# Expert tiles of a mixture layer: plain 128-row transfers from SyncE in place of GpSimd's gathers, in a decoder layer that is planned anew

## The chip, the cores and the metric

The kernel runs on one core of one Trainium2 chip. The metric is the device time of one execution in microseconds (us), of which the median over the runs is shown. Beside it stands one profiled execution, with a trace of every instruction.

## The reference

The input is x, 8 sequences (the kernel's batches b = 0 to 7) of 112 tokens of 256 numbers, and for each a context of 375 rows of 256 with a mask.

```python
x = x + attention(layernorm(x))            # 16 heads of 16
x = x + cross(layernorm(x), ctx, mask)     # 16 heads of 16, keys and values from ctx
x = x + ffn(x)

def ffn(h):
    xr = rms_norm(h) * norm_w
    rw, sel = top_k(softmax(xr @ Wg.T), 2)      # 2 of 8 experts for each token
    rw = rw / rw.sum(-1, keepdims=True)
    xe = rows of xr sorted by (sequence, expert)
    k, v, f = xe @ Wk[e].T, xe @ Wv[e].T, xe @ Wf[e].T      # weights of expert e
    q = swish(xe @ Wq.T); k = swish(k); g = log_sigmoid(f) / 8; slot = 1 - exp(g)
    o = gated slot attention over each (sequence, expert): 4 heads, 64 slots
    return rms_norm(sum of rw * o over a token's 2 experts) @ Wo.T
```

What matters here is xe: the rows of all sequences that chose one expert have to come together, to be multiplied by that expert's weights.

## The kernel before

The work is cut into stages, such as one head group's scores or one tile's projection. A planner in the kernel file (class `Plan`, lines 142 to 483) puts them in one static order for each of five engines: T is PE (TensorE), V is VectorE (DVE), A is ScalarE (ACT), P is GpSimd (POOL), S is SyncE (SP, which only issues transfers). Each stage is declared by `add` with the stages that it waits for, an estimated cost (`COST`, line 52) and a due time; `run` then takes, stage by stage, the one that is ready and most urgent. `BIAS` (line 96) shifts the due time of each kind of stage, `SLACK` (line 116) is a tolerance for each engine, and `LANDS` (line 145) says how long a kind of transfer is taken to be under way. Each engine then issues its stages in that order, one after the other, with waits on semaphores. An instruction that waits holds everything behind it on its engine.

The first two thirds of the span are the two attentions, batch by batch. The stages of this part that come up below:

- `stats`: VectorE computes mean and variance of a batch's 112 rows, GpSimd adds eps (line 1732 ahead of the third norm, line 1734 ahead of the first two) and raises to the power -1/2 (line 1736).
- `xn` and `y` on VectorE (lines 1176 and 1271): the rows normalized by these statistics, xn ahead of an attention (twice for a batch) and y ahead of the experts. Each is one tensor_scalar of 112 x 256.
- `fold` on GpSimd (line 1756): the experts' weights wm times norm_w, 16 pieces of 128 x 768. `mkb` (line 1761) makes the mask of a batch.
- `scatter` on GpSimd (line 1775): the rows y of a batch are written to the DRAM buffer xs_d by two indirect transfers, each token once for each of its two experts, at the row numbers idu (VectorE, line 1327). In xs_d the rows of an expert lie one behind the other.

The experts' rows are worked on in 21 tiles of 128 rows. They come in three lists, `LISTS = ((6, 3), (7, 2), (8, 16))`: three tiles can start when 6 batches are scattered, two when 7 are, and 16 when all 8 are. For each list PE's stage `idx` (line 969) multiplies a one-hot matrix by constants, and VectorE's stage `lg` (lines 1350 and 1351) casts two tables from it: idg, the 128 row numbers of each tile, and eti, the offset of its expert's weights. PE loads the offsets into registers (`regs` for the first two tiles of a list, line 979, and line 997 for the others).

For tile t the stages are: `gx` (GpSimd, line 1791), the indirect transfer that gathers its 128 rows from xs_d into one of RX = 4 buffers xs, by the row numbers in idg; `x` (PE, line 817), two transposes; `pkf` and `pvx` (PE, line 814), the matmuls by the weights that its register names; `sp` and `sig` (ScalarE) and `ls` (VectorE, lines 1422 and 1425) and `kk` (line 1428), which put the result into one of RD = 2 buffers kd; and `kd` (SyncE, line 798), the store of 128 x 768 to kd_d. So ls of tile t waits for the store of tile t - 2 to have landed, and pkf of tile t for ls of tile t - 2. The rows come back by gathers `gk` (GpSimd, line 1829) for the scan of each batch.

`W` on GpSimd (lines 1807 and 1810) makes a matrix of 0 and 1 for each batch that PE uses to sort the batch's rows (matmuls "ps<-W,yq" in the profile). The first W is preceded by a memset of hz (line 1797). The product "ps<-dlt,oneb" is PE's stage `pb`.

The gather before (lines 1783 to 1793):

```python
if t == 0:
    e.wait_ge(l_zero, 16 * NB)
if t == GT0[g]:                       # the first tile of a list
    e.wait_ge(v_li, 6 * g + 6)        # its tables
    for i in range(RY):               # every scatter of its batches has landed
        e.wait_ge(d_sc[i], 32 * len(range(i, LISTS[g][0], RY)))
if t >= RX:
    e.wait_ge(t_xT, t - RX + 1)       # the buffer is free
e.indirect_dma_start(
    out=xs[:, t % RX, :], out_offset=None, in_=xs_d.ap(),
    in_offset=bass.IndirectOffsetOnAxis(ap=idg[:, t:t + 1], axis=0)).then_inc(d_xs[t % RX], 16)
```

Of the kernel before, what the change touches and what calls it, by code (L numbers as in the profile page):

```python
# [94 lines left out]
BIAS = {
    "T": {"G": -1680, "R": -2914, "Sc": -2756, "Ss": -3946, "at": -597, "cb": 4000, "cnt": -133, "combine0": 3761,
          "cross_q": 442, "fT": 2577, "fo": 2378, "idx": 19, "inf": 3592, "kTx": -3661, "logits": -205, "nrm0": 871,
          "nrm1": 914, "okx0": -1258, "okx1": -3906, "onT0": 778, "onT1": -441, "oproj0": 2693, "oproj1": 125,
          "ovx1": -294, "pb": -12, "pkf": 310, "pvc": 53, "pvs": -1075, "pvx": 342, "qTx": -373, "qgT": -3984,
          "qk": -1221, "regs": 70, "siT": 201, "sta": -27, "stx": 2022, "tm": -152, "tpc": -251, "tqs": -1364,  # L100
# [1823 lines left out]
```

## Time and profile before

| what | us |
|---|---|
| median of 3 runs | 424.67 |
| the runs | 427.0, 424.67, 424.45 |
| the profiled execution's own time | 425.68 |
| its span in the profile | 423.9 |
| busy: PE, VectorE, ScalarE, GpSimd | 396.6, 306.1, 288.5, 154.1 |

The span is the time from the first to the last instruction that the profile shows. PE's busy time is that of its matmuls, transposes among them (a transpose is a matmul with the identity). The granted clock is the share of TensorE's full speed that the chip allows in a stretch. Rows that name a releaser (`[1.86 <-DMA xs<-xs_d,idg]`) say how long the engine stood idle ahead of the row and what ended it.

### The profile page before, as it was taken

To read this page: it belongs to the slowest core of one execution; us is meant where nothing else is said; L and a number is where in the kernel's file an instruction comes from. 1 tells how busy PE (TensorE), PEld (TensorE's weight loads), DVE (VectorE), ACT (ScalarE), POOL (GpSimd) and SP (SyncE) were. 2 spreads that over 40 slices of the span, in tenths; PEclk is the share of its full clock that TensorE was granted. 3 is DMA by queue.
4 is the path that set the end of the run, shared out by engine and by line. 5 is a ranking of instruction groups with operands and counts; after the bars stand their busy time and mean duration, and the time that the engine had idled before them with its cause. 6 is when DMAs were issued, how large, how long until landed. Compare 5 with 4: busy or idle time off the path is not lost.

```text
span 423.9 us, 11266 instructions
## 1 busy us (share of the span) xinstructions
PE 396.6 (94%) x3867; PEld 297.2 (70%) x3867; DVE 306.1 (72%) x988; ACT 288.5 (68%) x782; POOL 154.1 (36%) x214
## 2 busy tenths in 40 slices
PE   7888999999899799999999895999899999999995
PEld 5766687878667578777677554556567888878884
DVE  3777788688779587787685886597365867798662
ACT  4123677969579189699998674677878755568642
POOL 4502323030246153433006587485203443424220
PEclk9998999999989699999999999999999999999999
DMA  7949555345344221121101144335525222031201
GB/s 205 172 131 335 202 172 169 118 122 171 102 129 160 76 54 42 39 75 49 42 5 56 48 142 154 111 113 162 189 80 210 67 66 78 23 90 46 67 17 39
DMA packets 21190, 45.87 MB, mean 108 GB/s; under 512 B 2792, under 2 KB 12104, under 8 KB 21136
## 3 DMA queue, kind: packets, MB, share of 16 engines
q1 hardware_dynamic: 17680, 33.84, 25.9%
q0 software_dynamic: 3056, 10.10, 8.4%
q10 hardware_dynamic: 400, 1.22, 0.9%
q8 instruction: 33, 0.54, 0.5%
q14 instruction: 21, 0.17, 0.1%
HBM read 26.80 MB, written 18.35 MB: 107 GB/s over the span
## 4 chain that ended last, share of the span: by engine, by line
PE 68%; DVE 10%; POOL 6%; DMA 6%; issue 5%; ACT 3%; SPq 1%; POOLq 0%; DVEq 0%; ACTq 0%
PE ps L814 49%; PE ps L817 19%; POOL xs_d L1775 2%; DMA kd_d<-kd 2%; DMA xbo<-in_x 2%; POOL Wb L1807 2%; DVE y L1271 1%; DVE sc L1238 1%; DMA xs<-xs_d,idg 1%; DMA kv<-kd_d,idk 1%; POOL xs L1791 1%; POOL st L1736 1%; ACT u L1636 1%; ACT u L1634 1%; DVE nms L1245 1%
## 5 line engine op out<-in xcount | busy, mean ns | idle before, releaser
L1571 ACT ACTIVATE sc<-sc,nm 112x375 f32<-112x375 f32 x128 | 74.3, 610 | 1.6 <-DVE nm L1238 1.4
L1238 DVE CUSTOM_DVE_ANT_0 sc<-ps,mkb 112x375 f32<-112x375 f32 x128 | 64.6, 541 | 12.5 <-PE ps L814 12.5
L814 PE MATMUL ps<-wm,xsT 128*128 x168 | 62.0, 506 | 1.0 <-DVE kd L1425 0.6
L817 PE MATMUL ps<-cst,sc 112*125 112x112 f32 x384 | 55.7, 282 | 1.0 <-ACT pT L1579 0.5
L1579 ACT ACTIVATE pT<-ps 125x448 f32<-125x448 f32 x96 | 51.3, 545 | 6.9 <-PE ps L817 6.6
L817 PEld LDWEIGHTS ps<-cst,sc 112*125 112x125 f32 x384 | 47.4, 188 | 12.0 <-issue 7.7
L814 PEld LDWEIGHTS ps<-wm,xsT 128*128 128x128 f32 x168 | 30.3, 194 | 22.0 <-issue 19.8
L1565 ACT ACTIVATE pT<-ps 112x448 f32<-112x448 f32 x32 | 17.1, 544 | 36.5 <-PE ps L817 32.5
L1245 DVE TENSOR_REDUCE nms<-ps 112x2 f32<-112x224 f32 x64 | 22.4, 382 | 12.2 <-PE ps L814 12.1
L814 PE MATMUL ps<-cxT,cqT 32*112 32x375 f32 x256 | 29.5, 530 | 0.4 <-DVE nm L1238 0.4
L1836 POOL TENSOR_TENSOR qg<-okb,dc 112x256 f32<-112x256 f32 x16 | 11.8, 740 | 41.0 <-ACT okb L1677 40.9
L1791 POOL DMA_INDIRECT xs<-xs_d,idg x21 | 20.7, 986 | 15.2 <-PE ps L817 9.8
L1775 POOL DMA_INDIRECT xs_d<-y,idu x16 | 15.8, 989 | 28.0 <-DVE idu L1327 24.5
L814 PE MATMUL ps<-pT,cxp 125*32 125x112 f32 x768 | 25.6, 267 | 0.0
L1677 ACT ACTIVATE okb<-okb,sm 112x64 f32<-112x64 f32 x64 | 21.4, 341 | 5.1 <-DVE sm L1474 4.9
L1422 DVE SCALAR_TENSOR_TENSOR kd<-ps,u 128x512 f32<-128x512 f32 x21 | 14.4, 685 | 14.1 <-ACT u L1638 8.2
L1829 POOL DMA_INDIRECT kv<-kd_d,idk x16 | 15.4, 963 | 19.5 <-PE ps L814 12.3
L1223 DVE TENSOR_TENSOR scs<-ps,nms 112x448 f32<-112x448 f32 x32 | 19.9, 622 | 2.7 <-PE ps L817 0.2
L1634 ACT ACTIVATE u<-ps 128x512 f32<-128x512 f32 x21 | 12.5, 595 | 13.6 <-PE ps L814 13.3
L817 PE MATMUL ps<-cst,scs 112*112 112x112 f32 x128 | 19.5, 286 | 2.1 <-DVE scs L1223 2.0
L814 PEld LDWEIGHTS ps<-pT,cxp 125*32 125x32 f32 x768 | 17.7, 111 | 5.3 <-issue 2.4
L1732 POOL TENSOR_SCALAR st<-st 112x1 f32<-112x1 f32 x8 | 1.5, 192 | 52.4 <-DVE st L1169 52.2
(236 smaller groups left out, 969.9 us busy)
## 6 DMA issues: line engine op xcount, KB each, us to landing
kd_d<-kd SPq DMA_DIRECT2D x21, 384.0 KB, 2.8
xs_d<-xs SPq DMA_DIRECT2D x8, 896.0 KB, 5.0
wm<-in_wmoe SPq DMA_DIRECT2D x8, 768.0 KB, 5.1
cxp<-in_ctx SPq DMA_DIRECT2D x8, 420.4 KB
cxT<-in_ctxT SPq DMA_DIRECT2D x32, 93.8 KB, 3.4
mki<-in_mask SPq DMA_DIRECT2D x8, 164.1 KB, 5.6
out<-xbo SPq DMA_DIRECT2D x8, 112.0 KB, 1.9
cst<-in_consts ACTq DMA_DIRECT2D x1, 634.0 KB, 9.5
```

The lines of the kernel that those rows point to most:

```text
L814: return e.matmul(o, l, r, start=start, stop=stop)
L817: return e.transpose(o, i, ident[0:n, 0:n])
L1223: e.tensor_tensor(scs[:, i, :, :].rearrange("p (a g) n -> p a g n", a=2), ps[0:S, b0:b1 + 1:b1 - b0, 0:2 * S].rearrange("p a (g n) -> p a ...
L1238: e.tensor_tensor_reduce(sc[:, m % RS, j, :], ps[0:S, bk, 0:NK], mkb[:, b % 2, :], 1.0, 3e38, ALU.add, ALU.min, nm[:, m % RS, j:j + 1]).th ...
L1245: e.tensor_reduce(nms[:, m % 2, 2 * j:2 * j + 2], ps[0:S, bk, 0:2 * S].rearrange("p (g n) -> p g n", g=2), axis=X, op=ALU.max).then_inc(v_ ...
L1565: e.activation(pT[0:S, n % RP, 4 * S * i:4 * S * i + 4 * S], ps[0:S, slot["tq", u_, i][0], 0:4 * S], ACT.Exp).then_inc(a_xp, 1)
L1571: e.activation(sc[:, n % RS, j, :], sc[:, n % RS, j, :], ACT.Exp, bias=nm[:, n % RS, j:j + 1], scale=-1.0).then_inc(a_ex, 1)
L1579: e.activation(pT[:, n % RP, 4 * S * i:4 * S * i + 4 * S], ps[0:KC, slot["tp", u_, i][0], 0:4 * S], ACT.Copy).then_inc(a_cp, 1)
L1634: e.activation(u[:, r, :], ps[:, slot["pkf", t][0], 0:512], ACT.Abs).then_inc(a_sp, 1)
L1677: last = e.activation(w, w, ACT.Exp, bias=s4[:, h:h + 1], accum_out=s4[:, 4 + h:5 + h])
L1775: e.indirect_dma_start(out=xs_d.ap(), out_offset=bass.IndirectOffsetOnAxis(ap=idu[:, k, b:b + 1], axis=0), in_=y[:, b % RY, :], in_offset= ...
L1791: e.indirect_dma_start(out=xs[:, t % RX, :], out_offset=None, in_=xs_d.ap(), in_offset=bass.IndirectOffsetOnAxis(ap=idg[:, t:t + 1], axis= ...
```

## The change

The gather of a tile moves from GpSimd to SyncE and becomes a plain transfer. Since the rows of an expert lie one behind the other in xs_d, a tile is 128 consecutive rows and only the number of the first is wanted. SyncE loads it from the table eti into a register and issues a transfer from xs_d at that row. The waits ahead of it are those of the gather before. The table idg goes. eti gets a second row, PE's idx gives one partition in place of 128, and VectorE's lg is one cast in place of two.

```diff
+            first = e.alloc_register("first_row")
...
+                elif what == "gx":
+                    g = TG[t]
+                    if t == 0:
+                        e.wait_ge(l_zero, 16 * NB)
+                    if t == GT0[g]:
+                        e.wait_ge(v_li, 6 * g + 6)
+                        for i in range(RY):
+                            e.wait_ge(d_sc[i], 32 * len(range(i, LISTS[g][0], RY)))
+                    if t >= RX:
+                        e.wait_ge(t_xT, t - RX + 1)
+                    e.load(first, eti[0:1, 0, t:t + 1])
+                    row = e.snap(first, min_val=0, max_val=NE * CAP - 128)
+                    e.dma_start(xs[:, t % RX, :], xs_d[bass.ds(row, 128), :]).then_inc(d_xs[t % RX], 16)
...
-                    mm(ps[:, bk, 0:GNT[b]], cst[0:NQ, C_VA:C_VA + 128], m)
+                    mm(ps[0:1, bk, 0:GNT[b]], cst[0:NQ, C_VA:C_VA + 1], m)
...
-                    e.tensor_copy(idg[:, GT0[b]:GT0[b] + GNT[b]], ps[:, k0, 0:GNT[b]]).then_inc(v_li, 1)
-                    e.tensor_copy(eti[:, GT0[b]:GT0[b] + GNT[b]], ps[0:1, k0, GNT[b]:2 * GNT[b]]).then_inc(v_li, 1)
+                    e.tensor_copy(eti[:, :, GT0[b]:GT0[b] + GNT[b]], cols(k0, 2, GNT[b], 1)).then_inc(v_li, 2)
...
-                    if what == "gx":
...
-                        e.indirect_dma_start(
-                            out=xs[:, t % RX, :], out_offset=None, in_=xs_d.ap(),
-                            in_offset=bass.IndirectOffsetOnAxis(ap=idg[:, t:t + 1], axis=0)).then_inc(d_xs[t % RX], 16)
```

The planner learns of it (gx is now a stage of S with cost 0.5 and is taken to land in 2.7 us in place of 3.2). Five other costs are changed too, every entry of BIAS is new, and so is SLACK. With that the whole order is another, on all engines.

```diff
-        add("P", ("gx", t), 1.0, r - 80, [("T", ("x", t - RX)), ("V", ("lg", g))] + moved)
+        add("S", ("gx", t), 0.5, r - 80, [("T", ("x", t - RX)), ("V", ("lg", g))] + moved)
...
-SLACK = {"T": 0.0, "V": 0.05, "A": 0.0, "P": 0.94, "S": 0.0}
+SLACK = {"T": 0.15, "V": 0.06, "A": 0.07, "P": 2.2, "S": 0.0}
```

In the rows of an order below, a row is a line of the kernel, an operation and what it writes and reads, with a count where it repeats. Some lines have moved by 3 to 16 between the two files.

GpSimd from the memset of hz on, before. "Wb" twice and "W" are one stage W, "DMA xs" a gather, "DMA xs_d" the scatter of batch 7:

```order
L1797 MEMSET hz 128x1024
L1807 TENSOR_SCALAR Wb<-cst,pos 112x224 x2
L1810 TENSOR_TENSOR W<-Wb 112x224
L1791 DMA xs<-xs_d,idg 128x256 x2
L1807 TENSOR_SCALAR Wb<-cst,pos 112x224 x2
L1810 TENSOR_TENSOR W<-Wb 112x224
L1807 TENSOR_SCALAR Wb<-cst,pos 112x224 x2
L1810 TENSOR_TENSOR W<-Wb 112x224
L1775 DMA xs_d<-y,idu 7168x256 x2
L1807 TENSOR_SCALAR Wb<-cst,pos 112x224 x2
L1810 TENSOR_TENSOR W<-Wb 112x224
L1791 DMA xs<-xs_d,idg 128x256 x8
```

The same place in the order of after:

```order
L1799 MEMSET hz 128x1024
L1809 TENSOR_SCALAR Wb<-cst,pos 112x224 x2
L1812 TENSOR_TENSOR W<-Wb 112x224
L1809 TENSOR_SCALAR Wb<-cst,pos 112x224 x2
L1812 TENSOR_TENSOR W<-Wb 112x224
L1809 TENSOR_SCALAR Wb<-cst,pos 112x224 x2
L1812 TENSOR_TENSOR W<-Wb 112x224
L1790 DMA xs_d<-y,idu 7168x256 x2
L1809 TENSOR_SCALAR Wb<-cst,pos 112x224 x2
L1812 TENSOR_TENSOR W<-Wb 112x224
```

The two gathers (tiles 3 and 4) that stood between the first two W are gone, and so are the eight behind the scatter. Three W in one run stand ahead of the scatter as before.

PE around `idx` of the last list, before. "ps<-oh,cst" is idx, a pair of "ps<-wm,xsT 128x512" is the pkf of one tile (tile 3 above, tile 4 below), and ISA rows compute a register's value:

```order
L814 MATMUL ps<-lst,cst 56x1
L992 ISA
L814 MATMUL ps<-wm,xsT 128x512
L992 ISA
L814 MATMUL ps<-wm,xsT 128x512
L814 MATMUL ps<-oh,cst 128x16
L814 MATMUL ps<-oh,cst 1x16
L992 ISA
L814 MATMUL ps<-wm,xsT 128x512
L992 ISA
L814 MATMUL ps<-wm,xsT 128x512
```

And after:

```order
L830 MATMUL ps<-lst,cst 56x1
L830 MATMUL ps<-W,yq 128x224 x2
L1008 ISA
L830 MATMUL ps<-wm,xsT 128x512
L1008 ISA
L830 MATMUL ps<-wm,xsT 128x512
L1008 ISA
L830 MATMUL ps<-wm,xsT 128x512
L1008 ISA
L830 MATMUL ps<-wm,xsT 128x512
L830 MATMUL ps<-oh,cst 1x16 x2
```

idx stands behind the pkf of both tiles. Its product is 1 partition where it was 128. Further on, `pb` (ps<-dlt,oneb), which stood ahead of the transposes of tiles 5 and 6, stands between them.

GpSimd around the statistics of batch 2, before. Line 1732 is the statistic ahead of y, line 1734 one ahead of xn, and "wm" the folds:

```order
L1732 TENSOR_SCALAR st<-st 112x1
L1736 TENSOR_TENSOR st<-st,epow 112x1
L1756 TENSOR_SCALAR wm<-wm,bqk 128x768 x4
L1761 TENSOR_SCALAR mkb<-mki 112x375
L1734 TENSOR_SCALAR st<-st 112x1
L1736 TENSOR_TENSOR st<-st,epow 112x1
L1768 TENSOR_TENSOR xbo<-x1,rw_sb 112x256
L1756 TENSOR_SCALAR wm<-wm,bqk 128x768 x3
```

And after, where the lines are 1747, 1749 and 1771. The first statistic is that of batch 2:

```order
L1747 TENSOR_SCALAR st<-st 112x1
L1751 TENSOR_TENSOR st<-st,epow 112x1
L1749 TENSOR_SCALAR st<-st 112x1
L1751 TENSOR_TENSOR st<-st,epow 112x1
L1771 TENSOR_SCALAR wm<-wm,bqk 128x768
L1783 TENSOR_TENSOR xbo<-x1,rw_sb 112x256
L1771 TENSOR_SCALAR wm<-wm,bqk 128x768 x2
L1776 TENSOR_SCALAR mkb<-mki 112x375
L1771 TENSOR_SCALAR wm<-wm,bqk 128x768
L1747 TENSOR_SCALAR st<-st 112x1
L1751 TENSOR_TENSOR st<-st,epow 112x1
L1771 TENSOR_SCALAR wm<-wm,bqk 128x768
L1749 TENSOR_SCALAR st<-st 112x1
```

The run of four folds behind the statistic of batch 2 is gone: another small statistic follows it. One fold each now stands directly behind a statistic for xn (once here, once some rows above) and behind that of batch 3 (line 1747, the second). Ahead of that, the two folds behind the statistic of batch 1 stand as they did.

On SyncE the stores of kd stood alone, one after the other. Now the transfers of tiles 0 to 4 come first, then the stores of tiles 0 to 2, the transfers of 5 to 8, the store of 3, the transfer of 9, the store of 4, the transfers of 10 to 12, the stores of 5 and 6, the transfers of 13 and 14, the stores of 7 and 8, and so on by pairs to the end.

## Rows read from the trace of the kernel before

**Rows 1.** Stages: engines' busy time (instructions), granted clock, DMA share, GB/s.
```profile
50.00:100.00 50.00, 49.69 (x645) 38.71 (x644) 40.98 (x137) 39.31 (x90) 12.97 (x23) 1.00 0.51 160
100.00:150.00 50.00, 45.25 (x537) 33.20 (x526) 38.84 (x123) 33.89 (x84) 15.79 (x20) 0.90 0.38 121
...
258.00:264.00 6.00, 1.69 (x7) 1.14 (x7) 3.98 (x9) 1.33 (x4) 3.97 (x6) 0.91 0.66 223
...
sum 424.00, PE 396.60 PEld 297.20 DVE 306.14 ACT 288.54 POOL 154.09; mean PE 33.05 PEld 24.77 DVE 25.51 ACT 24.05 POOL 12.84
```

**Rows 2.** Timeline of PE, 250 to 276 us: start, us, operation, [idle before].
```profile
250.44 1.98 PE L814 MATMUL ps<-wm,xsT 128*128 x4
...
258.05 0.23 PE L814 MATMUL ps<-dlt,oneb 56*112 56x56 bf16 x1
260.14 0.41 PE L817 MATMUL ps<-cst,xs 128*128 128x128 f32 x2 [1.86 <-DMA xs<-xs_d,idg]
262.99 0.66 PE L817 MATMUL ps<-cst,xs 128*128 128x128 f32 x2 [2.45 <-DMA xs<-xs_d,idg]
263.44 5.89 PE L814 MATMUL ps<-wm,xsT 128*128 x12
...
271.41 4.75 PE L814 MATMUL ps<-wm,xsT 128*128 x12
```

**Rows 3.** Timelines of VectorE, GpSimd and PE, 135 to 141 us.
```profile
135.68 3.67 DVE L1271 TENSOR_SCALAR y<-xbo,st 112x256 f32<-112x256 f32 x1 [0.52 <-POOL st L1736]
...
135.64 3.55 POOL L1756 TENSOR_SCALAR wm<-wm,bqk 128x768 f32<-128x768 f32 x4
...
139.49 0.38 PE L817 MATMUL ps<-cst,y 112*128 112x112 f32 x2 [2.46 <-DVE y L1271]
140.91 0.97 PE L814 MATMUL ps<-cmb,idb 112*112 112x224 bf16 x4 [1.04 <-DVE scs L1223]
```

**Rows 4.** Durations of y (line 1271) in ns: least, median, most; first and last start.
```profile
L1271 DVE TENSOR_SCALAR y<-xbo,st x8: 407/413/3670, 91.1 to 240.7; 112x256 f32<-112x256 f32 x8
```

**Rows 5.** Stretches behind that gap, columns as in rows 1.
```profile
140.00:144.00 4.00, 3.08 (x32) 2.34 (x36) 1.53 (x4) 0.45 (x2) 0.00 (x0) 0.50 0.07 9
144.00:148.40 4.40, 4.40 (x42) 2.81 (x35) 2.59 (x9) 1.38 (x4) 0.00 (x0) 0.68 0.45 175
```

**Rows 6.** Timeline of GpSimd, 244 to 259 us.
```profile
244.23 1.07 POOL L1791 DMA_INDIRECT xs<-xs_d,idg  x1 [0.22 <-issue]
...
251.61 1.09 POOL L1775 DMA_INDIRECT xs_d<-y,idu  x1 [0.16 <-issue]
...
257.01 1.06 POOL L1791 DMA_INDIRECT xs<-xs_d,idg  x1 [0.27 <-issue]
258.38 0.97 POOL L1791 DMA_INDIRECT xs<-xs_d,idg  x1 [0.30 <-issue]
```

**Rows 7.** Timeline of VectorE, 249 to 278 us.
```profile
249.34 0.23 DVE L1327 CAST idu<-idf 112x2 int32<-112x2 f32 x1
...
253.15 0.15 DVE L1351 CAST eti<-ps 1x16 int32<-1x16 f32 x1
...
271.63 0.41 DVE L1428 TENSOR_TENSOR kd<-ps,sg 128x256 f32<-128x256 f32 x1
...
277.38 0.68 DVE L1422 SCALAR_TENSOR_TENSOR kd<-ps,u 128x512 f32<-128x512 f32 x1
```

**Rows 8.** DMA issues: the scatters, median us from issue to landing last.
```profile
xs_d<-y,idu POOLq DMA_INDIRECT x16, 2.6
```

**Rows 9.** The stores of kd (line 798): ns least, median, most; landing.
```profile
L798 SPq DMA_DIRECT2D kd_d<-kd x21: 319/320/352, 243.5 to 326.6; - x21
...
DMA to landing us min/median/max: 2.3/2.8/4.4
```

**Rows 10.** Timeline of PE at 32 us.
```profile
32.42 0.59 PE L814 MATMUL ps<-pT,va 112*32 112x112 f32 x16 [1.81 <-issue]
```

**Rows 11.** Waits, longest sums first: us in total, times, longest.
```profile
DVE kd L1422 <- DMA kd_d<-kd: 6.0, 6, 2.9
```

More of the change, by code:

```diff
@@ L92 @@
         "stats1": (0.91, 0.88), "stats2": (0.84, 0.84), "xn0": (0.75, 0.73), "xn1": (0.76, 0.73)},
-    "S": {"zero": (0.45, 0.45), "later": (0.7, 0.7), "kd": (0.35, 0.35), "out": (0.3, 0.3), "ldmask": (0.75, 0.75), "ldctx": (0.35, 0.35), "ldctxT": (1.8, 1.8)},
+    "S": {"gx": (0.5, 0.5), "zero": (0.45, 0.45), "later": (0.7, 0.7), "kd": (0.35, 0.35), "out": (0.3, 0.3), "ldmask": (0.75, 0.75), "ldctx": (0.35, 0.35), "ldctxT": (1.8, 1.8)},
 }
 BIAS = {
[L96 to L100, printed above, removed]
[8 rows of a table removed]
@@ L109 @@
-    "A": {"cpc": -737, "cross_q": 29, "dec": -499, "dre": -57, "es": 1542, "exc": 2002, "fT": -102, "fs": 163,
-          "kTx": -863, "late": 1233, "oTc": -2500, "oTs": -606, "onT0": -1555, "onT1": 15, "ones": 869, "q": -2296,
[3 rows of a table removed]
-    "S": {"kd": 33, "later": -7, "ldctx": 173, "ldctxT": 95, "ldmask": -2, "out": 327},
+    "T": {"G": 487, "R": 371, "Sc": -32, "Ss": -2291, "at": -524, "cb": 1875, "cnt": -421, "combine0": -377,
+          "combine1": 618, "cross_q": 1588, "fT": -597, "fo": 3108, "idx": -316, "inf": 4000, "kTx": -28,
+          "logits": -2133, "nrm0": 256, "nrm1": 1290, "okx1": -3267, "onT0": -400, "onT1": -1559, "oproj0": 1926,
+          "oproj1": 1983, "ovx0": -23, "ovx1": -23, "pb": 67, "pkf": -1992, "pvc": -36, "pvs": 1073, "pvx": 538,
+          "qgT": -3074, "regs": 37, "siT": 621, "stx": 174, "tm": -1667, "tpc": -3102, "tqs": 22, "v": 106,
[9 rows of a table added]
+          "kTx": -322, "late": 340, "oTc": -333, "onT0": -1681, "ones": 63, "q": -1427, "qTx": 25, "qe": 3375,
+          "qgT": -1229, "qx": -218, "rwe": -259, "siT": 660, "sig": 1691, "sp": -144, "x": 1149, "xnT0": 52,
+          "xnT1": -577, "xps": 404, "yT": -531},
@@ L115 @@
+    "P": {"W": 1670, "bq": 90, "fold": -281, "foldq": 388, "gk": 204, "mkb": -2054, "qTf": 267, "qg": 525,
+          "qgf": 337, "scatter": 702, "set": -347, "stats0": -122, "stats1": -1834, "stats2": 1121, "xn0": -642,
+          "xn1": 7},
+    "S": {"gx": 1226, "kd": -44, "later": -1059, "ldctx": -275, "ldctxT": 81, "ldmask": 284, "out": -523, "zero": 65},
 }
-SLACK = {"T": 0.0, "V": 0.05, "A": 0.0, "P": 0.94, "S": 0.0}
+SLACK = {"T": 0.15, "V": 0.06, "A": 0.07, "P": 2.2, "S": 0.0}
 def kind(stage):
@@ L133 @@
 ENDS = {"S": "row", "cross_q": "half", "stx": "wide", "at": "half", "tm": "half", "pv": "column"}
-SWITCH, SHUN = 0.09, 0
+SWITCH, SHUN = 0.09, 0.0
 def modes(stage):
@@ L144 @@
            "VT": 0.146, "VV": 0.0, "PA": 0.1, "PT": 0.15}
-    LANDS = {"later": 8.0, "zero": 8.0, "gx": 3.2, "gk": 3.3, "scatter": 3.0, "kd": 2.5, "ldmask": 4.0, "ldctx": 3.0, "ldctxT": 4.0}
+    LANDS = {"later": 8.0, "zero": 8.0, "gx": 2.7, "gk": 3.3, "scatter": 3.0, "kd": 2.5, "ldmask": 4.0, "ldctx": 3.0, "ldctxT": 4.0}
     BOTH, SELF, CROSS = ("S", "max", "pv", "oT"), ("sb", "tq", "xp"), ("ex", "tp", "cp")
@@ L978, in _ @@
                     e.wait_ge(v_li, 6 * b + 6)
-                    e.load(regs[GT0[b]:GT0[b] + 2], eti[0:1, GT0[b]:GT0[b] + 2])
+                    e.load(regs[GT0[b]:GT0[b] + 2], eti[0:1, 1, GT0[b]:GT0[b] + 2])
                 else:
@@ L996, in _ @@
                         if t + 2 < NT and TG[t + 2] == TG[t]:
-                            e.load(regs[t + 2:t + 3], eti[0:1, t + 2:t + 3])
+                            e.load(regs[t + 2:t + 3], eti[0:1, 1, t + 2:t + 3])
                     elif what == "pvx":
@@ L1780, in _ @@
                     b, j = t // 2, t % 2
-                    if what == "gx":
-                        g = TG[t]
-                        if t == 0:
-                            e.wait_ge(l_zero, 16 * NB)
-                        if t == GT0[g]:
-                            e.wait_ge(v_li, 6 * g + 6)
-                            for i in range(RY):
-                                e.wait_ge(d_sc[i], 32 * len(range(i, LISTS[g][0], RY)))
-                        if t >= RX:
-                            e.wait_ge(t_xT, t - RX + 1)
-                        e.indirect_dma_start(
-                            out=xs[:, t % RX, :], out_offset=None, in_=xs_d.ap(),
-                            in_offset=bass.IndirectOffsetOnAxis(ap=idg[:, t:t + 1], axis=0)).then_inc(d_xs[t % RX], 16)
-                    elif what == "W":
+                    if what == "W":
                         if t == 0:
```

11 lines of the change are left out of this document (5 added, 6 removed), and 26 rows, old and new, of tables (BIAS, COST).

## The prediction

> **What bounds the kernel now.** I read the table of stages first [rows 1]. PE (TensorE) is busy for 396.6 of 424 us and GpSimd, from which the gathers are taken, for 154.1; so a lighter GpSimd is worth nothing by itself, only where PE waits for it. Where PE is full (49.69 of 50 us in 50 to 100, at granted clock 1.00) a new order can gain next to nothing, since PE's own work stays the same but for a few columns. The stages that stand out are 100 to 150 (4.75 us idle, clock 0.90) and 258 to 264 (4.31 of 6 us idle, clock 0.91); the start and the tail, where PE is idle too, hold none of the stages that are edited. Then I read PE's timeline there, which gives each gap and what ended it, and the timelines of the engines that ended it late.
>
> The edited gathers show as a wait of PE: 1.86 and 2.45 us ahead of the transposes of tiles 5 and 6, both ended by the gather's transfer [rows 2]. The clock falls with it: the twelve matmuls behind the gap take 5.89 us, the same twelve of the next pair of tiles 4.75.
>
> The other place is at 135 to 148 us. VectorE's y of batch 2 takes 3.67 us beside four folds of GpSimd that run for 3.55 [rows 3], while the median y takes 0.41 [rows 4]. PE stands idle 2.46 us for y and 1.04 us for VectorE's work queued behind it [rows 3], and then runs at granted clock 0.50 (1.2 of 2.4 GHz) and 0.68 [rows 5].
>
> **The change part by part.** *Gathers off GpSimd.* Of the 21 gathers, two stand in a chain that ends at PE: they go out at 244.23 and one pace of 258.38 - 257.01 = 1.37 us later, ahead of the scatter of batch 7 [rows 6]. The scatter begins at 251.61 though its indices are ready at 249.34 + 0.23 = 249.57 [rows 7]. Wb and W of another tile come behind it, and only then the gathers of tiles 5 and 6, at 257.01 and 258.38. In the new order hz and three tiles' W stand ahead of the scatter with no gather between, so it starts at about 249.7, its second half 1.4 later, and 2.6 us from issue to landing [rows 8] put the rows there at 253.7.
>
> What is late next is the list. The table that the gather reads is cast by 253.15 + 0.15 = 253.30 [rows 7], behind PE's idx. In the new order idx stands behind the pkf of tiles 3 and 4, where it stood behind that of tile 3 alone. One pkf is four matmuls, 1.98 us [rows 2], so the table is there at about 255.2. SyncE then loads the row number and issues the transfer. The trace shows no such pair. The nearest rows: SyncE issues a store in 0.32 us [rows 9], and GpSimd paces its gathers at 1.37. I take 0.9 a tile, between them, since the load adds to an issue of 0.32 and nothing hides it. For the landing the nearest row is the store of kd, 384 KB in 2.3 to 4.4 us, median 2.8 [rows 9]; this transfer has a third of the bytes, and I take 2.5, with 2.3 and 4.4 as ends.
>
> Tile 5 is then issued at about 255.7 and there at 258.2, tile 6 at 259.1. PE comes to tile 5's transposes at 258.05, where dlt stood, which now stands behind them. It waits 0.15, works 0.41 + 0.23, and waits another 0.25. I round this up with half of the clock's loss to 1.0. The old cost was 1.86 + 2.45 + (5.89 - 4.75) = 5.45, so the gain is 4.5. By the slow ends tile 5 is there at 255.2 + 1.05 + 4.4 = 260.65 and tile 6 1.37 later; PE waits 2.6 + 0.7, the clock falls as now, and the gain is 1.0. By the fast ends all 5.45 go.
>
> *SyncE's queue.* From 243.5 us to the outputs SyncE now has nothing but the 21 stores of kd [rows 9]. 21 loads and issues, 21 x 0.9 = 19 us, go between them. They are free unless one holds a store. The gathers of tiles 11 and 12 now stand ahead of the store of tile 5; tile 12's waits for the transposes of tile 8, which PE does ahead of 271.41 [rows 2], so the queue is free by 271.41 + 2 x 0.9 = 273.2. The kk of tile 5 ends at 271.63 + 0.41 = 272.04 [rows 7], so the store is up to 1.2 late. Now it lands at 272.1 + 2.8 = 274.9, and ls of tile 7, which overwrites its buffer, runs at 277.38: a cover of 2.5. I cost it at 0; what it costs without the cover is the third rival.
>
> *Folds against VectorE.* In the new order only small statistics follow those of batch 2 on GpSimd, so y of batch 2 has no fold beside it, and its price goes: 2.46 + 1.04 us idle, and for the clock 3.08 x 0.50 + 4.40 x 0.32 = 3.0 [rows 3, 5], together 6.5. The two folds behind the statistics of batch 1 stay as they are. But at three places one fold now stands directly behind the statistics that release an instruction of y's form: y of batch 3 and two xn. Per fold VectorE was held (3.67 - 0.41) / 4 = 0.81 us. I charge 3 x 0.81 = 2.4, as if all of it reached PE. Net gain 4.1. Bounds: the holds are hidden (gain 6.5), or each gap also pays the 3.0 us of clock that the old one paid, 3 x 3.81 = 11.4 (loss 4.9).
>
> Rows 3 show the two long instructions side by side, and y began 0.04 us behind the folds. The Trainium skill's page "SBUF — State Buffer", section "Who interferes with whom", has a rule for this: VectorE's second port pair is shared with GpSimd as an exclusive lock, tensor_scalar can want it, and whoever issues first keeps it while the other is blocked. It speaks against the new order at the three places, for by that rule a fold behind the statistics comes first every time; if instead only a run of four folds did harm, the sum would be 2.4 lower.
>
> *The rest of the new order.* The tables of PE, VectorE and ScalarE are in another order nearly everywhere. The late issue on ScalarE that costs PE 1.81 us at 32 us [rows 10] stays ahead of the same work. I charge one more stall of this size, 1.8. Bounds: 1.8 gained (that stall goes) to 6.5 lost (one like that of batch 2). VectorE's table copy, one in place of two, saves 0.15 us off the path: nothing.
>
> Sum: -4.5 - 4.1 + 1.8 = -6.8. The profiled execution took 425.68 us, with a span of 423.9; it comes to 418.9. The median of the runs, 424.67, is 1.0 lower, so I predict **417.9 us**.
>
> **Rivals.** *One: the wait at tiles 5 and 6 stays*, because table, load and landing take the place of GpSimd's queue. For it: idx moved one pkf later, and SyncE's load is unmeasured. Against: the scatter is 1.9 us earlier, and W of a tile no longer stands between scatter and gather. The gain there is 1.0: -1.0 - 4.1 + 1.8 = -3.3, or 421.4.
>
> *Two: the three new holds starve PE and take its clock, as y of batch 2 did.* For it: PE's row for that batch waited for y at once. Against: xn feeds work that PE needs later, and one fold is a quarter of that hold. Then -4.5 + 4.9 + 1.8 = +2.2, or 426.9.
>
> *Three, the slower side: SyncE's queue, which is in order, holds kd.* A gather that waits, for transposes or its register, holds each store behind it, ls waits for the store, and pkf of the next pair for ls. For it: ls already waits for a landing of kd 6 times, 6.0 us [rows 11]. Against: the cover of 2.5 us. It decides from a store held over 2.5 us; at 4 us each of the eight pairs from tile 5 on loses 1.5, 12 us in all: -6.8 + 12 = +5.2, or 429.9.
>
> That the change doesn't do what it says is excluded for the gathers, which are gone from GpSimd's order. For y it is rival two's case.
>
> **How the numbers follow.** Forecast 0.54, rival one 0.20, two 0.11, three 0.15. A measurement of this kernel tells about 1%, 4.2 us, from no change: faster is under 420.4, slower over 428.9. Faster holds the forecast and 0.05 of rival one, 0.59; the rest of one and rival two are the same, 0.26; slower is rival three, 0.15. The forecast's own range goes from the kind ends (-5.45 - 6.5 and the rest at 0, 412.7) to 420.4. The whole range, 412.5 to 427.5, takes in rivals one and two and leaves most of three out.
>
> **What would show it.** Right: no more than 1 us of PE's wait for xs ahead of tiles 5 and 6; the scatter of batch 7 near 250; y of batch 2 at 0.4 us and the clock at 1.00 from 137 to 148; VectorE's waits for kd no larger. Wrong: 3 us or more of wait for xs (one); y or xn of 1.2 us and PE idle at a low clock behind it (two); 10 us or more of waits for kd with PE idle behind (three); or gaps of PE at places that this text does not name, several us in all.

## The result and the profile after

The changed kernel takes 411.98 us (median of 10 runs, 409.29 to 415.2), the kernel before, on the same chip, 425.85. The ratio is 0.967, with a 95% interval of 0.9634 to 0.9705. Three later measurements on other occasions gave 0.961 (0.9553 to 0.9667), 0.9643 (0.9608 to 0.9678) and 0.9662 (0.962 to 0.9705; this is e10). So the gain is 14 to 16 us where 6.8 was forecast, and the time lies 0.5 us under the range.

The profiled execution took 410.48 us, with a span of 408.6. The stages, in the columns of [rows 1]:

```profile
100.00:150.00 50.00, 47.69 (x629) 36.60 (x628) 39.91 (x133) 38.26 (x90) 21.81 (x26) 1.00 0.40 122
...
232.00:258.00 26.00, 23.82 (x97) 14.88 (x96) 21.61 (x74) 18.04 (x41) 12.02 (x15) 1.00 0.45 156
...
sum 409.00, PE 387.90 PEld 294.13 DVE 301.12 ACT 287.43 POOL 134.67; mean PE 32.33 PEld 24.51 DVE 25.09 ACT 23.95 POOL 11.22
```

The span is 15.3 us shorter. PE's busy time fell by 8.7 us, from 396.6 to 387.9, with the same count of 3867 instructions, and its idle time by 6.6, from 27.3 to 20.7.

The clock is a part of the 8.7. It is granted at 1.00 in both stages shown, where 100 to 150 had 0.90. In the kernel before, the stretches at half clock sum up to 17 us, and PE is busy in 16 of them; by my estimate it lost half of that there, 8.1 us. The changed kernel lost 2.7: 1.0 at its end, and 1.7 in its first matmuls (last section). So the clock accounts for some 5 us, and 3.4 are left, by which PE's matmuls in their new order are shorter at full clock: 388.5 against 385.2. Over all runs the mean granted clock is 0.980 to 0.983 in the kernel before, by occasion, and 0.992 to 0.994 in the changed one. That is a little over 1% of 424 us, again some 5 us. So about a third of the gain is the clock.

PE around the last list, to be read beside [rows 2]:

```profile
241.85 0.25 PE L830 MATMUL ps<-oh,cst 56*1 56x16 f32 x4
242.03 1.13 PE L830 MATMUL ps<-wm,xsT 128*128 x4
244.69 1.13 PE L830 MATMUL ps<-wm,xsT 128*128 x4 [1.53 <-DVE eti L1366]
245.66 1.68 PE L830 MATMUL ps<-W,yq 112*128 112x224 f32 x8
247.17 0.38 PE L833 MATMUL ps<-cst,xs 128*128 128x128 f32 x2
247.49 0.23 PE L830 MATMUL ps<-dlt,oneb 56*112 56x56 bf16 x1
247.65 0.44 PE L833 MATMUL ps<-cst,xs 128*128 128x128 f32 x2
```

The transposes of tiles 5 and 6 (the two rows of cst,xs) wait for nothing; the wait for xs that is left, 1.09 us, is ahead of tile 0. What is late is the table, and it shows one step earlier than I looked for it: the load of the registers of tiles 5 and 6 (`regs`), which PE does ahead of the pvx of tile 4 (244.69), waits 1.53 us for eti. VectorE and GpSimd at that place, beside [rows 6, 7], and SyncE's loads and transfers (ns least, median, most; first and last start; us to landing):

```profile
238.29 1.04 POOL L1790 DMA_INDIRECT xs_d<-y,idu  x1 [0.83 <-DVE idu L1343]
...
236.99 0.50 DVE L1343 CAST idu<-idf 112x2 int32<-112x2 f32 x1
...
243.75 0.17 DVE L1366 CAST eti<-ps 1x32 int32<-1x32 f32 x1
...
L812 SPq TENSOR_LOAD <-eti x21: 262/267/466, 219.2 to 280.1; - x21
...
L814 SPq DMA_DIRECT2D xs<-xs_d x21: 332/342/786, 219.8 to 280.5; - x21
...
DMA to landing us min/median/max: 1.9/2.1/4.9
```

The scatter now follows its indices, which are ready at 237.49, and begins 0.8 us behind them. GpSimd is hardly ahead of them: its third W ends at 237.45. The table is late by VectorE too: idx ends at 242.10, and the cast of eti comes 1.65 us later, where it came 0.28 behind idx before (252.87 and 253.15 [rows 7]). A load takes 0.27 us and an issue 0.34, and four transfers in a row take 2.83 us from 244.41 to the end of the fourth issue, (2.83 - 0.34) / 3 = 0.83 a tile (I took 0.9), with 2.1 to landing (2.5).

Y of batch 2, the xn beside a fold, and PE at the late issue, beside [rows 3, 10]:

```profile
154.85 0.38 DVE L1287 TENSOR_SCALAR y<-xbo,st 112x256 f32<-112x256 f32 x1
...
135.42 0.41 DVE L1192 TENSOR_SCALAR xn<-x,st 112x256 f32<-112x256 f32 x1
...
135.48 1.05 POOL L1771 TENSOR_SCALAR wm<-wm,bqk 128x768 f32<-128x768 f32 x1
...
34.85 0.59 PE L830 MATMUL ps<-pT,va 112*32 112x112 f32 x16 [0.49 <-issue]
```

y of batch 2 is not held. Nor is xn: it begins 0.06 us ahead of the fold, and it is the fold that is longer, 1.05 us against the 0.90 of a lone one. The wait of 1.81 us at the late issue [rows 10] is 0.49.

### The profile page after: what moved, and what is told of

It is laid out like the page before. It is cut to its first block, busy times and chain, and to the rows that moved or that the text cites. A ratio compares the mean times of both kernels' runs of the same rounds, so it can differ in the third digit from the quotient of the medians.

```text
span 408.6 us, 11331 instructions
## 1 busy us (share of the span) xinstructions
PE 387.9 (95%) x3867; PEld 294.1 (72%) x3867; DVE 301.1 (74%) x985; ACT 287.4 (70%) x782; POOL 134.7 (33%) x193
## 4 chain that ended last, share of the span: by engine, by line
PE 74%; DVE 12%; ACT 5%; issue 4%; DMA 3%; POOL 1%; DVEq 0%; ACTq 0%; POOLq 0%
PE ps L830 56%; PE ps L833 18%; DVE sc L1254 3%; DMA kv<-kd_d,idk 2%; ACT sc L1586 1%; POOL xs_d L1790 1%; DVE nms L1261 1%; DVE qkT L1209 1%; ACT pT L1594 1%; DVE y L1287 1%; DMA kd_d<-kd 1%; DVE sq L1308 1%; DVE kd L1437 0%; DVE kd L1443 0%; DVE oh L1361 0%
## 5 line engine op out<-in xcount | busy, mean ns | idle before, releaser
L1586 ACT ACTIVATE sc<-sc,nm 112x375 f32<-112x375 f32 x128 | 76.2, 614 | 3.9 <-DVE nm L1254 3.7
L830 PE MATMUL ps<-wm,xsT 128*128 x168 | 59.8, 492 | 2.5 <-DVE eti L1366 1.5
L1580 ACT ACTIVATE pT<-ps 112x448 f32<-112x448 f32 x32 | 16.7, 543 | 22.4 <-PE ps L833 22.0
L830 PE MATMUL ps<-cxT,cqT 32*112 32x375 f32 x256 | 28.5, 517 | 1.8 <-DVE nm L1254 1.3
L830 PE MATMUL ps<-pT,cxp 125*32 125x112 f32 x768 | 24.5, 263 | 0.5 <-ACT pT L1594 0.5
L1831 POOL DMA_INDIRECT kv<-kd_d,idk x16 | 15.3, 958 | 17.5 <-PE ps L830 8.9
L1776 POOL TENSOR_SCALAR mkb<-mki 112x375 bf16<-112x375 int32 x8 | 12.2, 1526 | 25.1 <-DVE nm L1254 24.8
L1809 POOL TENSOR_SCALAR Wb<-cst,pos 112x224 bf16<-112x224 f32 x16 | 13.3, 843 | 20.5 <-issue 15.9
L830 PE MATMUL ps<-xnT,wqk 128*128 128x112 f32 x128 | 17.9, 298 | 1.0 <-ACT xnT L1566 1.0
```

What stands on the lines that cost most here:

```text
L830: return e.matmul(o, l, r, start=start, stop=stop)
L1580: e.activation(pT[0:S, n % RP, 4 * S * i:4 * S * i + 4 * S], ps[0:S, slot["tq", u_, i][0], 0:4 * S], ACT.Exp).then_inc(a_xp, 1)
L1586: e.activation(sc[:, n % RS, j, :], sc[:, n % RS, j, :], ACT.Exp, bias=nm[:, n % RS, j:j + 1], scale=-1.0).then_inc(a_ex, 1)
L1831: e.indirect_dma_start(out=kv[:, t % RK, :], out_offset=None, in_=kd_d[0:128 * ((KDW[b] if b < len(KDW) else NT - 1) + 1), :], in_offset=b ...
```

## Experiments

The edits move stages in the finished order by a helper: `put(engine, stages, behind)` takes the stages out and puts them back directly behind another. Times are medians; each ratio is to the kernel before on the same chip, with its 95% interval.

| run | kernel | us | before | ratio |
|---|---|---|---|---|
| e1 | before, transfers by SyncE | 418.91 | 423.48 | 0.989 (0.984 to 0.9941) |
| e2 | before, folds of batch 2 moved | 419.34 | 423.48 | 0.9906 (0.987 to 0.9942) |
| e4 | before, late issue moved | 421.07 | 423.48 | 0.9937 (0.9907 to 0.9968) |
| e6 | before, all three | 411.91 | 423.48 | 0.973 (0.9689 to 0.977) |
| e11 | the same again | 413.88 | 424.19 | 0.9748 (0.9705 to 0.9792) |
| e12 | before, all three and folds of batch 1 | 412.88 | 424.99 | 0.9723 (0.9685 to 0.9762) |
| e0 | changed, again | 408.95 | 424.70 | 0.961 (0.9553 to 0.9667) |
| e13 | changed, a third time | 410.14 | 424.99 | 0.9643 (0.9608 to 0.9678) |
| e3 | changed, four folds at batch 1 | 413.10 | 424.70 | 0.9713 (0.9659 to 0.9767) |
| e8 | changed, no fold at batch 1 | 410.86 | 424.70 | 0.9663 (0.9609 to 0.9716) |
| e7 | changed, table earlier | 409.47 | 424.70 | 0.9615 (0.9561 to 0.9669) |
| e9 | changed, e7 and e8 together | 407.65 | 424.19 | 0.9619 (0.9574 to 0.9663) |
| e5 | changed, gathers on GpSimd | 422.18 | 424.19 | 0.9943 (0.9915 to 0.9971) |
| e10 | changed, five loads in the source, one on the chip | 409.38 | 424.19 | 0.9662 (0.962 to 0.9705) |
| e14 | changed, late issue earlier | 416.19 | 424.99 | 0.9795 (0.9761 to 0.9829) |

**The gathers alone, in the old order (e1).** The planner's tables and orders of before with the changed kernel's instructions:

```diff
+plan.order["P"] = [s for s in plan.order["P"] if s[0] != "gx"]
+put("S", [gx 0 to 4, kd 0 to 2, gx 5 to 8, ...], ("ldctx", NB - 1))   # the order of the changed kernel
```

> The kernel before with its planner's tables and orders, only the gathers are plain transfers issued by SyncE, placed between the stores of kd as in the changed kernel. Theory (the gather wait is one of several separate gains): PE's waits of 1.86 and 2.45 us at tiles 5 and 6 go, and the clock's loss of 1.1 behind them, at most 1.5 comes back as a wait for the table: 4 to 5.5 us faster than before, the stall at 139 us unchanged. Rival (the new order as a whole makes the gain, and the transfers alone do nothing, since the table or the scatter is as late as the gathers were): within 1.5 us of before, with a wait of 3 us or more at tiles 5 and 6.

4.6 us faster, the theory's size. On PE's timeline one wait is left ahead of the transposes of tiles 5 and 6, and y of batch 2 is held as before:

```profile
256.76 0.66 PE L847 MATMUL ps<-cst,xs 128*128 128x128 f32 x4 [1.47 <-DVE ge L1413]
...
136.93 0.38 PE L847 MATMUL ps<-cst,y 112*128 112x112 f32 x2 [2.51 <-DVE y L1301]
```

The 1.47 us are no longer a wait for rows: VectorE's work on another stage (ge) ends it.

**The folds (e2).**

```diff
+put("P", [("fold", 4), ("fold", 5), ("fold", 6), ("fold", 7)], ("xn", 1, 5))
```

> The kernel before, with one edit: the four folds that stood directly behind the statistics of batch 2 on GpSimd are moved behind the next xn addition, into the following run of folds. Theory (the folds block y): y of batch 2 takes 0.41 us, PE's waits of 2.46 and 1.04 us go and the granted clock stays 1.00 in 137 to 148: 5 to 6.5 us faster than before. Rival (y is late for another reason, or what stands behind it is): y short, but PE idle at the same place and 0 to 2 us faster.

VectorE's row of y and PE's row at the place of the old wait:

```profile
134.86 0.41 DVE L1281 TENSOR_SCALAR y<-xbo,st 112x256 f32<-112x256 f32 x1 [0.53 <-POOL st L1746]
...
136.86 0.56 PE L824 MATMUL ps<-cmb,idb 112*112 112x224 bf16 x4 [0.46 <-ACT pT L1589]
```

The hold goes with its neighbours: y takes 0.41 us, PE's 2.46 and 1.04 us are down to 0.46, and the clock is at 1.00 from 137 to 148. The medians show 4.1 us, under the theory's 5. The two profiled spans differ by 423.9 - 417.5 = 6.4, but the profiled execution of before, 425.68 us, is itself 2.2 over its median on this occasion. Over the four runs the mean granted clock is no higher than before, 0.982 against 0.983. So the part of the theory that is the clock, 3.0 us, did not come back on average.

**The late issue (e4).**

```diff
+put("A", [("late", 0)], ("xp", ("s", 1, 0), 1))
```

> The kernel before, with one edit: ScalarE's late issue of three loads stands one stage later, behind the softmax part of the second head pair instead of ahead of it, as in the changed kernel. Theory (ScalarE's 2 us of issue hold up PE at 32 us, and the clock pays with it): the wait of 1.81 us falls to 0.5 or less, the clock in 14 to 50 goes from 0.95 to 1.00: 2 to 3.5 us faster than before. Rival (the issue then holds the stage behind it just as long): within 1 us.

2.4 us faster. The wait of 1.81 us, with one of 0.39 behind it, is replaced by three shorter ones:

```profile
30.65 0.59 PE L824 MATMUL ps<-pT,va 112*32 112x112 f32 x16 [0.24 <-issue]
32.10 0.39 PE L827 MATMUL ps<-cst,on 112*128 112x112 f32 x2 [0.86 <-DVE on L1265]
33.21 0.56 PE L824 MATMUL ps<-cmb,idb 112*112 112x224 bf16 x4 [0.72 <-DVE scs L1233]
```

The time is in the theory's range, but its reading does not fit. The waits fell by 0.4 us in all, from 1.81 + 0.39 to 0.24 + 0.86 + 0.72, and the clock in 31 to 42 stayed at 0.84. Over the runs the mean granted clock is 0.985 against 0.983, an estimate of 1 us. What made up the rest of the gain, and whether the clock rose because of this edit, is not shown.

**All three (e6, e11).**

> The kernel before with its own tables and the three edits together: transfers by SyncE, the four folds moved, ScalarE's late issue one stage later. Theory (the gain of the change is the sum of these local gaps, each with its clock): 11 to 14 us faster than before, about the changed kernel's 412. Rival (the replanned order has gains that no single gap accounts for): 7 us or less, that is 418 or more.

> The kernel before with the three edits once more, beside the others, for its distance to the changed kernel: a ratio of 0.973 within 0.004 if the new order has a further gain of about 2 us, 0.967 or less if the three edits are all of it.

11.6 and 10.3 us faster; the three gains alone add up to 4.6 + 4.1 + 2.4 = 11.1. So the times add up, within the intervals (some 3 us for the sum), and together they are about three quarters of the change. What they consist of adds up less well: the mean granted clock is 0.984, 0.982 and 0.985 with one edit, 0.983 with none, and 0.995 and 0.993 with all three. Between 0.973 and 0.9748 on one side and 0.961 to 0.967 on the other 3 to 4 us remain.

**A fourth edit, and the changed kernel beside it (e12, e13).** The two folds behind the statistics of batch 1 are moved behind the next xn:

```diff
+put("P", [("fold", 0), ("fold", 1)], ("xn", 1, 4))
```

> The kernel before with the three edits (transfers by SyncE, the four folds of batch 2 moved, ScalarE's late issue one stage later) and a fourth: the two folds directly behind the statistics of batch 1 are moved behind the next xn addition. Theory (the old order's remaining distance to the changed kernel is the wait at the statistics of batch 1, 1.25 us, and the clock that falls behind it in some executions, 1.5): 1.3 to 2.8 us faster than with three edits, a ratio of 0.967 to 0.971, and the clock at 1.00 from 114 to 128. Rival (the distance is spread over the order): 0.973 to 0.975 as with three edits.

> The changed kernel beside the other two, for their distance on one chip: a ratio of 0.961 to 0.967 to the kernel before.

The wait of 1.25 us at 116 is gone, but the ratio is the one with three edits. The rest, 412.88 - 410.14 = 2.7 us between the medians, is not at batch 1. At the start the old order has more idle time, 1.8 us against 0.9, and, in this execution, a lower clock; first the row of e12, then that of e13:

```profile
31.00:42.00 11.00, 9.21 (x106) 7.19 (x106) 8.96 (x24) 3.64 (x9) 3.35 (x5) 0.84 1.02 291
...
31.00:42.00 11.00, 10.10 (x129) 7.35 (x131) 8.07 (x22) 4.75 (x12) 3.79 (x6) 1.00 0.94 311
```

Over the whole span neither is the difference. The engines' busy times in e12 and e13, with spans of 410.4 and 409.6:

```profile
PE 389.7 (95%) x3867; PEld 292.9 (71%) x3867; DVE 300.9 (73%) x985; ACT 287.9 (70%) x782; POOL 133.9 (33%) x193
...
PE 387.2 (95%) x3867; PEld 293.2 (72%) x3867; DVE 300.7 (73%) x985; ACT 287.7 (70%) x782; POOL 134.3 (33%) x193
```

PE is idle for 20.7 us in e12 and for 22.4 in e13, so the old order does not wait longer. What differs is how long PE is busy at full clock. In the table, "clock" is my estimate of what the lower clock cost: half of PE's busy time in the stretches granted at 0.50, and 1.7 us where the first sixteen matmuls were slow (last section).

| profile | PE's order | PE busy | clock | busy at full clock | idle |
|---|---|---|---|---|---|
| before | old | 396.6 | 8.1 | 388.5 | 27.3 |
| e6 | old | 388.5 | 1.6 | 386.9 | 21.1 |
| e11 | old | 392.6 | 5.1 | 387.5 | 21.5 |
| e12 | old | 389.7 | 1.7 | 388.0 | 20.7 |
| changed | new | 387.9 | 2.7 | 385.2 | 20.7 |
| e0 | new | 385.6 | 1.7 | 383.9 | 21.2 |
| e13 | new | 387.2 | 2.2 | 385.0 | 22.4 |

In all seven profiles of the old order PE is busy for 386.9 to 388.6 us at full clock, in all ten of the new one for 383.9 to 385.7. The matmuls of e6, e11 and e12 are those of the changed kernel; only their order differs. (Where a matmul ends is modelled by the profile, so busy and idle time are its reckoning.) So the profiles place about 3 us of the remainder in PE's own order. No run moves that order alone, and which neighbours make the 3 us is not shown.

**The late issue in the new order (e14).**

```diff
+put("A", [("late", 0)], ("oT", ("s", 0, 1)))
```

> The changed kernel, with one edit: ScalarE's late issue stands four stages earlier, where it stood in the kernel before, ahead of two softmax parts that PE waits for. Theory (the place of this issue alone decides the stall at 32 us): PE idle 1.3 to 2 us there, 1.5 to 3 us slower than the changed kernel. Rival (in the new order PE has other work at that place): within 1 us.

(The issue moved by two stages, not by four, and now stands ahead of one softmax part and of xnT of batch 3. In the kernel before, that xnT was done 8 us ahead of the issue, at 21.42, so this is not the old place.) 6.0 us slower, twice what was expected. PE's timeline and the stage, beside the row of e13 for the clock:

```profile
29.18 3.64 PE L840 MATMUL ps<-xnT,wqk 128*128 128x112 f32 x16 [2.59 <-ACT xnT L1576]
...
14.00:31.00 17.00, 13.37 (x154) 10.84 (x152) 12.04 (x33) 4.36 (x10) 3.00 (x3) 0.95 0.85 186
31.00:42.00 11.00, 10.29 (x117) 8.14 (x116) 8.18 (x23) 3.02 (x7) 3.51 (x6) 0.93 0.79 257
```

PE waits 2.59 us for xnT, which stands behind the issue on ScalarE, and the sixteen matmuls behind the wait take 3.64 us where in the changed kernel (28.24, not beside a wait) they take 2.04. So this place costs some 4 us by itself. The two profiled executions are only 2.2 us apart, 413.65 and 411.44, the fastest of e14 and the slowest of e13; over the runs the mean granted clock is 0.987 against 0.993, an estimate of 2.5 us of the 6.0. Two stages on one engine decide it, but this is the price of holding xnT and not of the old stall.

**Dose of the folds in the new order (e3, e8).** Four folds, or none, directly behind the statistics of batch 1, where the changed kernel has two:

```diff
+put("P", [("fold", 0), ("fold", 1), ("fold", 2), ("fold", 3)], ("stats", 2, 1))   # e3
+put("P", [("fold", 0), ("fold", 1)], ("mkb", 4))                                  # e8
```

> The changed kernel once more, on the chip of the three next to it, for comparison with them: a ratio of 0.967 to the kernel before, as measured, within 0.004.

> The changed kernel, with one edit: four folds in a row stand directly behind the statistics of batch 1 on GpSimd, where two stood. Theory (VectorE is held for as long as the run of folds lasts, and PE starves behind it): y of batch 1 takes 3.4 to 3.7 us in place of 1.74, PE's wait behind it grows from 1.2 to 2.8 or more, the clock may fall behind it: 1.6 to 5 us slower than the changed kernel. Rival (only the place in the first kernel's order made the hold dear; here PE has other work): y as long, but PE's wait under 1.6 us and less than 1 us slower.

> The changed kernel, with one edit: the two folds directly behind the statistics of batch 1 are moved behind the mask of batch 4 on GpSimd. Theory (the same as above, dose zero): y of batch 1 takes 0.41 us, PE's wait of 1.16 us at 114 us goes, 0.8 to 1.3 us faster than the changed kernel. Rival (the mask then blocks y, or the next wait is as late): within 0.4 us.

VectorE's y of batch 1 with four folds, with none, and with two (the changed kernel), then PE's wait with four and with two:

```profile
111.58 3.50 DVE L1297 TENSOR_SCALAR y<-xbo,st 112x256 f32<-112x256 f32 x1
...
111.46 0.40 DVE L1297 TENSOR_SCALAR y<-xbo,st 112x256 f32<-112x256 f32 x1
...
112.37 1.74 DVE L1287 TENSOR_SCALAR y<-xbo,st 112x256 f32<-112x256 f32 x1
...
115.23 0.38 PE L843 MATMUL ps<-cst,y 112*128 112x112 f32 x2 [2.92 <-DVE y L1297]
...
114.26 0.38 PE L833 MATMUL ps<-cst,y 112*128 112x112 f32 x2 [1.16 <-DVE y L1287]
```

y is held until the run of folds ends: 0.40, 1.74, 3.50 us, and PE's wait is none, 1.16, 2.92. With four folds the kernel is 4.2 us slower (413.10 against 408.95), of which 1.76 is the longer wait and 1.4 the clock (0.88 in 116 to 128). With none it is not faster: its median is 1.9 over that of e0, though the wait is gone from the trace. That 1.2 us is too small to see beside runs that scatter over 4 us.

**The table earlier, and both (e7, e9).**

```diff
+put("T", [("idx", 2)], ("pkf", 3))
+put("V", [("lg", 2)], ("pd", 0))
```

> The changed kernel, with one edit: PE's idx of the last list stands ahead of the projection of tile 4 again and VectorE's cast of the table directly behind the last step of the list ahead of it. Theory (what is left of the gather wait is the late table): PE's wait of 1.53 us for eti at 244.69 goes and no wait for xs takes its place, 1.0 to 1.5 us faster than the changed kernel. Rival (the scatter's landing or the transfer is as late as the table): the wait moves to the transposes of tile 5 and the time stays within 0.5 us.

> The changed kernel with two edits together: idx and the cast of the last list earlier, and the two folds behind the statistics of batch 1 moved behind the mask. Each alone took its wait of PE away and showed no gain beyond the scatter of runs. Theory (each is worth about 1 us, too little to see alone): 1.5 to 2.7 us faster than the changed kernel, a ratio of 0.957 to 0.961. Rival (what they free is given back at the scan's first wait for kv): no faster than 0.961 to 0.967.

In e7 the wait for eti is gone, and none for xs comes at tiles 5 and 6. The time stays within 0.5 us of e0: in its profile the scan's first wait for kv is 1.96 us, against 0.89 and 1.08 in two profiles of the changed kernel (the first and e0). Two more profiles of that have 2.10 (e13) and 0.51 (e10), so this doesn't show that the gain is given back there; it was not seen. e9 has the lowest median of all, 407.65, but its interval covers the changed kernel's. That it beats it is not shown.

**Gathers on GpSimd, in the new order (e5).** The orders of the changed kernel, with the gathers put between GpSimd's stages about as in the kernel before:

```diff
+plan.order["S"] = [s for s in plan.order["S"] if s[0] != "gx"]
+put("P", [gx 0 to 2], ("stats", 2, 6)); put("P", [gx 3, gx 4], ("W", 0))
+put("P", [gx 5 to 12], ("W", 3)); put("P", [gx 13, gx 14], ("W", 5))
+...
```

> The changed kernel's planned order on all engines, but the gathers are GpSimd's indirect transfers again, put between its other stages as in the kernel before (three ahead of the scatter of batch 6, two behind the first W, eight behind the fourth W, and so on). Theory (the move off GpSimd is worth 4 to 5 us in either order, for two gathers and one W go ahead of what PE waits for): PE waits 3 us or more for xs at tiles 5 and 6, and the kernel is 3 to 6 us slower than the changed one, a ratio of about 0.975 to the kernel before. Rival (in the new order the table is the bound, so the gathers would be hidden): within 1.5 us of the changed kernel, 0.961 to 0.967.

422.18 us: nearly all of the gain is gone, 12 to 14 us by the ratios, where the theory said 3 to 6. PE's waits and two stages:

```profile
249.65 0.60 PE L837 MATMUL ps<-cst,xs 128*128 128x128 f32 x2 [3.34 <-DMA xs<-xs_d,idg]
251.44 0.66 PE L837 MATMUL ps<-cst,xs 128*128 128x128 f32 x2 [0.96 <-DMA xs<-xs_d,idg]
...
292.75 0.38 PE L837 MATMUL ps<-cst,kv 112*128 112x112 f32 x2 [2.23 <-DMA kv<-kd_d,idk]
295.92 0.61 PE L837 MATMUL ps<-cst,kv 112*128 112x112 f32 x2 [2.79 <-DMA kv<-kd_d,idk]
...
240.00:256.00 16.00, 11.34 (x38) 7.04 (x37) 9.76 (x29) 6.94 (x14) 10.66 (x11) 0.80 0.42 139
256.00:300.00 44.00, 38.11 (x150) 23.79 (x149) 26.33 (x87) 29.65 (x61) 22.28 (x26) 0.93 0.42 136
```

The wait for xs is the expected one (4.3 us). To it come the clock (0.80 and 0.93, where two of the changed kernel's profiles have 1.00 throughout) and 5.0 us of waits for kv: the scan's first gathers, at 287.04 and 289.55, stand behind the tiles' gathers on GpSimd. That the new order lacks the room that the old one had for both is my reading of this. This is one placement of the gathers, made by hand; a better one was not tried.

**SyncE's queue (e10).**

```diff
-e.load(first, eti[0:1, 0, t:t + 1])
+for _ in range(5):
+    e.load(first, eti[0:1, 0, t:t + 1])
```

> The changed kernel, but SyncE loads the row's number five times ahead of each transfer; one load takes 0.27 us, so each transfer goes out 1.1 to 1.4 us later and a pair of them holds the stores of kd behind it by 2.2 to 2.8. Theory (the queue matters at the start of a list, where PE waits for the transfers, and not for the stores, which have some 2.5 us of cover): PE waits for xs at the first tiles of the lists, 2 to 5 us slower than the changed kernel, and VectorE's waits for kd stay under 8 us. Rival (the third of the prediction: stores held back pile up): VectorE's waits for kd over 10 us and 8 us or more slower.

The edit did not reach the chip. SyncE's register loads in the trace of e10:

```profile
L813 SPq TENSOR_LOAD <-eti x21: 262/267/465, 217.5 to 278.5; - x21
```

They are 21, one for each transfer, as in the changed kernel, and four transfers in a row take 2.83 us as there. So e10 is the changed kernel once more (0.9662, beside 0.967, 0.961 and 0.9643) and tests neither theory. How much slack SyncE's queue has, no run shows.

What can be said of the third rival comes from the changed kernel's profile, VectorE's longest sum for a landing of kd, as in [rows 11]:

```profile
DVE kd L1437 <- DMA kd_d<-kd: 4.1, 1, 4.1
```

It is one wait, where before six took 6.0 us. PE's wait for kv, for which the stores must have landed, is 0.9 us, and was 1.0. So the stores were not held back in a way that cost PE time.

## Why the prediction was wrong

The direction was right, and so was the claim that the gathers and the folds each make a gain of their own. The sum, 6.8 us, was half of the measured one, 14 to 16.

- *Gathers off GpSimd, 4.5 predicted.* Right in mechanism and size in the order it was worked out from: e1 measured 4.6. Most steps held too: the table is late next, 0.83 us a tile, 2.1 to landing. Three points were off. The scatter begins 0.8 us behind its indices, not 0.1. The late table stops PE at the register load of tiles 5 and 6, not at the transposes, and VectorE's order makes it late as well as the place of idx. And the term isn't the same in the new order, where taking the gathers back costs 12 to 14 us in the one placement tried (e5).
- *y of batch 2, 6.5 predicted.* Right mechanism: e2 removes the folds and the hold is gone, e3 lengthens them and it grows. By the medians it is worth 4.1. PE's waits fell by 3.0 us, from 2.46 + 1.04 to 0.46; the term's other 3.0, for the clock, was mis-sized. It was read from one execution, and over the runs of e2 the mean granted clock is 0.982 as it was (0.983).
- *Three holds, 2.4 predicted as a loss: the step that failed.* "As if all of it reached PE." No xn was held, and y of batch 3 came when no fold ran. I had read the order of each engine, not who would be first. At both places VectorE began 0.06 us ahead of the fold. The Trainium skill's page "SBUF — State Buffer", section "Who interferes with whom", says that the one who issues first keeps the ports and the other is blocked, and the trace agrees on who is held (y takes 3.50 us behind folds in e3, the fold 1.05 behind xn). It differs on how long: the page gives the ports for one instruction, and y was held for four folds; and the fold, which began with 0.35 us of xn to go, grew by only 0.15. What failed was my conclusion that a fold behind the statistics is first every time.
- *The rest of the new order, 1.8 predicted as a loss: the step that failed most.* "The late issue on ScalarE that costs PE 1.81 us at 32 us stays ahead of the same work." It did not: it comes one stage later, and that move alone gives 2.4 in the old order (e4), though not by the way that I expected. I read only whether the issue was still there, not what stood behind it on ScalarE and what PE had to do meanwhile; e14 shows how much that can cost, 6.0. The larger part is a premise: "a new order can gain next to nothing, since PE's own work stays the same". At full clock PE is busy for 384 to 386 us in the new order, and for 387 to 389 in the old one (table at e12). Beside the 4.6 and the 4.1 the rest of the new order gave 5 to 7 us in all, where I charged a loss of 1.8 and allowed a gain of 1.8 at most.
- *Rivals.* One (the table takes the place): its wait came, 1.53 us, and e7 shows that it is worth less than can be measured. Two (the three new holds): did not happen. Three (SyncE's queue): did not happen in the changed kernel's profile, with one wait of 4.1 us for kd; how near it came is not shown, as e10 did not test it.

With these corrections the terms in the old order are 4.6 + 4.1 + 2.4 = 11.1, and 3 to 4 us remain. The profiles put about 3 of them into PE's busy time at full clock. That is an account from profiles and not an experiment: it stays open which part of PE's new order saves them.

## What to carry to other kernels

When a change brings a new order, price the gaps of the old order that the new one removes, and not only the edited stage: look up each gap of PE over 1 us and see in the new order what now stands behind the instruction that caused it. Compare PE's busy time at full clock as well: here a new order made the same matmuls 3 us shorter, and no gap shows that. A gap of an engine whose clock can fall costs more than its length, but by how much differs from one execution to the next, so take such a term from several executions. Room freed on an engine can be worth more in an order that is planned for it: here the gathers cost 4.6 us in the old order and 12 to 14 when put back into the new one.
